# A graph-attention layer over 64 batches: the two bias products placed on 32-row quarters of the array, beside the first two outer products

### Which function is being tuned?

```python
def layer(x, adj, W, b, w_src, w_dst, H_w, H_b):
    f = relu(layernorm(x))
    h = einsum('bnd,ade->bane', f, W)              # 12 heads of 32
    th = tanh(h)
    attn = (th @ w_src) + swapaxes(th @ w_dst, 2, 3)
    attn = where(attn >= 0, attn, 0.2 * attn)
    attn = softmax(where(~adj, -999.0, attn), axis=-1)
    out = elu(heads_side_by_side(attn @ h + b))
    gate = sigmoid(f @ H_w.T + H_b)
    return x + gate * out + (1 - gate) * f
```

### Which lines change?

The bias of the gate now lies in rows 64 to 66 of one table of 128 rows, the bias of the heads in rows 96 to 98, and each product uses only its own 32 rows (64 to 95, 96 to 127) instead of all 128. The first two outer products behind them use rows 0 to 31 and 32 to 63, as before. The table is filled by six small DMAs instead of three, and they are issued behind the transposing DMA of batch 0 instead of ahead of it.

```diff
--- before.py
+++ after.py
@@ -49,6 +49,8 @@
 NK = 4 * H
 EXW = NK + 1
 BR = P // 2
+G_ROW = 64
+V_ROW = 96
 BC = D // BR
 W_, Q_, R_, U_ = (slice(i * H, (i + 1) * H) for i in range(4))
 WS = 64.0
@@ -88,7 +90,7 @@
         bias = sb("bias", [P, BC])
         bias_rest = sb("bias_rest", [P, BC])
         bias_part = sb("bias_part", [P, 3, BC], BF16)
-        bias_tab = sb("bias_tab", [P, 2, D], BF16)
+        bias_tab = sb("bias_tab", [P, D], BF16)
         dst_w = sb("dst_w", [P, KC])
         src_w = sb("src_w", [P, KC])
         warm = sb("warm", [P, 1])
@@ -258,9 +260,6 @@
             sp.dma_start(adj_in[:, 0:DG, :], a_v[0]).then_inc(adj_here[0], 16)
             sp.wait_ge(shifts_split, 1)
             sp.dma_start(shifts_tab[0:3, :], shifts_part[:, :, :]).then_inc(shifts_here, 16)
-            sp.wait_ge(bias_step, 5)
-            for j in range(3):
-                sp.dma_start(bias_tab[j:j + 1, :, :], bias_part[:, j, :]).then_inc(bias_tab_here, 16)
             def transpose_h(n):
 
                 sp.wait_ge(lo_ready, n + 1)
@@ -268,8 +267,19 @@
                 sp.dma_start_transpose(hT[:, n % 3, :, :].rearrange("p t (c i) -> p (t c) i", c=KC),
                                        h_half[:, n % 2, :, :].rearrange("p t d -> p (t d)")).then_inc(hT_here[n % 3], 16)
 
+            def place_biases():
+
+                sp.wait_ge(bias_step, 5)
+                for w in range(2):
+                    for j in range(3):
+                        row = G_ROW + 32 * w + j
+                        sp.dma_start(bias_tab[row:row + 1, :], bias_part[w * BR:w * BR + BR, j, :])\
+                            .then_inc(bias_tab_here, 16)
+
             for n in range(NB):
                 transpose_h(n)
+                if n == 0:
+                    place_biases()
                 if n in (0, 2, 6):
                     q = (1, 2, 3)[(0, 2, 6).index(n)]
                     load(q, q % 2, (q + 1) * DG)
@@ -504,7 +514,7 @@
             dve.memset(dst_cols[:, :], 0.0)
             dve.memset(src_cols[:, :], 0.0).then_inc(zeroed, 1)
             dve.memset(shifts_tab[:, :], 0.0)
-            dve.memset(bias_tab[:, :, :], 0.0)
+            dve.memset(bias_tab[:, :], 0.0)
             dve.memset(plus_one[0:BR, :], 0.0)
             dve.memset(plus_one[BR:P, :], 1.0)
             dve.memset(ones_bf[:, :], 1.0)
@@ -817,9 +827,10 @@
                     for c in range(KC):
                         pe.matmul(g, lo[c], W_hi[:, 1, c, :], start=False, stop=False)
                     if n == 0:
-                        pe.wait_ge(bias_tab_here, 3 * 16)
-                    pe.matmul(g, ones_bf[:, :], bias_tab[:, 0, :], start=False, stop=True).then_inc(gate_made, 1)
-                    pe.matmul(hv, ones_bf[:, :], bias_tab[:, 1, :], start=False, stop=True,
+                        pe.wait_ge(bias_tab_here, 6 * 16)
+                    pe.matmul(g, ones_bf[G_ROW:G_ROW + 32, :], bias_tab[G_ROW:G_ROW + 32, :], start=False, stop=True)\
+                        .then_inc(gate_made, 1)
+                    pe.matmul(hv, ones_bf[V_ROW:V_ROW + 32, :], bias_tab[V_ROW:V_ROW + 32, :], start=False, stop=True,
                               skip_group_check=True).then_inc(hvb_made, 1)
                     first_outer(km + 1, 0)
                     first_outer(km + 1, 1)
```

### What did one profiled run look like?

The page is one execution under the profiler, slowest core; times in us unless marked ns, Lnnn a source line. Parts: engine busy times, 40 slices in busy tenths (PEclk is TensorE's granted clock), DMA queues, the critical chain, the costliest instruction groups (busy, mean ns, idle before and its releaser), DMA issues. The chain is left out here.

```text
span 495.9 us, 12719 instructions
## 1 busy us (share of the span) xinstructions
PE 476.1 (96%) x4010; PEld 373.7 (75%) x4010; DVE 394.4 (80%) x874; ACT 312.7 (63%) x904; POOL 378.9 (76%) x781
## 2 busy tenths in 40 slices
PE   4889999999999999999999999999999999999993
PEld 2557788778877887788778877887788788878762
DVE  6527888888898888888988888888888888986674
ACT  4566676667666666676676667766766676666420
POOL 4545778888888888898888888988888888885434
PEclk9789999999999999999999999999999999999998
DMA  5551404417172442617162350717144161312021
GB/s 166 116 102 34 99 18 96 104 26 157 33 165 34 121 63 52 133 31 166 34 160 23 82 117 19 166 33 161 27 106 87 34 150 34 97 34 81 3 79 49
DMA packets 78874, 40.81 MB, mean 82 GB/s; under 512 B 61655, under 2 KB 78808, under 8 KB 78808
## 3 DMA queue, kind: packets, MB, share of 16 engines
q1 hardware_dynamic: 77846, 39.99, 35.9%
q10 hardware_dynamic: 962, 0.01, 0.1%
HBM read 14.82 MB, written 12.58 MB: 55 GB/s over the span
## 5 line engine op out<-in xcount | busy, mean ns | idle before, releaser
L720 PEld LDWEIGHTS ps_o<-uhv,Ew 128*128 128x128 f32 x1536 | 234.4, 194 | 2.8 <-issue 2.1
L720 PE MATMUL ps_o<-uhv,Ew 128*128 128x33 f32 x1536 | 230.8, 235 | 0.7 <-DVE f L581 0.5
L565 DVE SCALAR_TENSOR_TENSOR Ew<-ps_X,adj_m 128x384 f32<-128x384 f32 x256 | 128.8, 543 | 1.9 <-PE ps_X L696 1.9
L416 ACT ACTIVATE th<-ps_hv 128x384 f32<-128x384 f32 x64 | 31.4, 490 | 96.3 <-PE ps_hv L791 96.3
L360 POOL TENSOR_TENSOR o_sb<-f,xh 128x384 f32<-128x384 f32 x64 | 63.8, 997 | 15.5 <-DVE f L598 15.5
L344 POOL TENSOR_TENSOR f<-f,h 128x384 f32<-128x384 f32 x64 | 64.0, 1001 | 9.4 <-ACT h L433 4.8
L763 PE MATMUL ps_hv<-W_hi,hT 128*128 128x384 f16 x192 | 63.0, 328 | 6.5 <-DMA hT<-h_half 6.5
L364 POOL TENSOR_TENSOR xh<-x_in,h 128x384 f32<-128x384 f32 x64 | 63.9, 999 | 3.3 <-ACT h L433 3.3
L669 DVE TENSOR_TENSOR h_half<-h,h_half 128x384 f16<-128x384 f32 x64 | 58.1, 907 | 10.3 <-ACT h_half L438 10.3
L747 PE MATMUL ps_g<-W_hi,hT 128*128 128x384 f16 x192 | 63.7, 332 | 0.0
L754 PE MATMUL ps_g<-W_lo,hT 128*128 128x384 f16 x192 | 63.6, 331 | 0.0
(11 more groups left out here) (98 smaller groups left out, 1030.3 us busy)
## 6 DMA issues: line engine op xcount, KB each, us to landing
x_in<-x SPq DMA_DIRECT2D x15, 768.0 KB, 6.4
out<-o_sb SPq DMA_DIRECT2D x15, 768.0 KB, 4.8
adj_in<-adjT SPq DMA_DIRECT2D x16, 64.0 KB, 7.3
hT<-h_half SPq DMA_TRANSPOSE x64, 2.8
out<-o_sb SPq DMA_DIRECT2D x4, 192.0 KB, 1.9
W_sb<-W SPq DMA_DIRECT2D x1, 576.0 KB, 4.0
x_in<-x SPq DMA_DIRECT2D x1, 576.0 KB, 5.4
W_sb<-HwT SPq DMA_DIRECT2D x1, 576.0 KB, 6.7
```

Source lines behind the costliest of these rows:

```text
L565: dve.scalar_tensor_tensor(out=Ew[:, u, :].rearrange("p (a i) -> p a i", a=UG), in0=ps_X[u % 2][:, 0:UG * P].rearrange("p (a i) -> p a i", ...
L720: last = pe.matmul(ps_o[:, cols], Ew[:, u, pos * P:(pos + 1) * P], uhv[:, k % RING, cols], start=True, stop=True)
```

### How long did it take before?

| reading | value |
|---|---|
| median of 3 runs | 496.9 us (496.89 to 497.81) |
| the profiled execution, its own time | 498.02 us |
| its span | 495.9 us |
| mean granted TensorE clock | 0.986 |
| PE busy | 476.1 us, 96% |
| PEld (weight loads) busy | 373.7 us, 75% |
| DVE busy | 394.4 us, 80% |
| POOL busy | 378.9 us, 76% |
| ACT busy | 312.7 us, 63% |

### What was expected?

TensorE was taken as the fullest engine in the steady part, also waiting for VectorE every second slot. Of 64 x 0.3 = 19 us, half was counted, about 10 us, giving 487 us, range 477 to 497.

### Faster or slower?

The kernel now needs 3.6% less time.

The changed kernel takes 479.44 us (median of 4 runs, 478.78 to 479.99) against 497.36 us for the kernel before (median of 4): a ratio of 0.9637, 95% interval 0.9615 to 0.966. That is 17.9 us less.

A forecast was written before the change was run, and what follows sets the result against it.

The forecast's parts named there:

- The size of the saving in PE: Bias and outer products on TensorE: all four take about 0.38 us, giving back 0.3 us a slot, 19 us in all.
- What lies on the path: Slots without mask work pass the 0.3 us; in the others VectorE's Ew may hold PE; half of 19 us counted.
- may slip in ahead of xh: In mask-work slots, VectorE's h_half is ready earlier and may precede POOL's xh; no separate size given.
- strongest case against: h_half held behind two POOL operations, six DMAs delaying early loads: nothing gained, 499 us; slower was given 0.10.
- Taking the six small DMAs as nothing: At the kernel's start, the six small bias DMAs overlap other set-up and count as nothing.

### Why the change gave more than was predicted

**The main cause.** The kernel became 17.9 us faster (497.36 to 479.44) because four TensorE products of 384 columns, each on its own 32 of the 128 rows (a row quarter), start together. Two full bias products and two side-by-side outer products had taken 0.68 us from the first bias to the next full product; now the four start within 0.01 us and 0.27 us pass, plus a gap of 0.1 us ahead of them that had been part of the 0.68. With both biases put on the same quarter as the first outer product, still 32 rows each, they follow each other at 0.17 us and the kernel takes 497.55 us, no different from before. With only one bias moved it takes 491.17 us.

**The size of the saving in PE: right, a little low.** The forecast was 0.38 us for the four and 0.30 us gained a slot, 19 us in all. Measured was 0.32 us a slot. Cleanest are pairs of slots in which no VectorE instruction holds PE up: 14.10 us with no bias moved (read where GpSimd's xh addition was made to wait for h_half in the kernel before), 13.78 us with one moved, 13.46 us with both, which is 0.16 us for each bias in each slot.

**The gap between the forms.** Going from full products to 32-row products cost 0.1 us once on entering (0.26 us from one start to the next instead of 0.16) and about as much on leaving (0.27 us). The Trainium skill, page "TensorEngine Tiling (Array Packing)", section "Key Properties", says that a change of tiling mode drains the engine while tiles run in parallel. The trace agrees with the second, by four starts within 0.01 us. The gap of 0.1 us fits the first, though no run tells a drain from another cost of the change of form. The gap was paid before the change too, for the outer products, so the biases joined without a new one.

**What lies on the path: this step failed.** The prediction counted on half of the 19 us, about 10 us and 487 us in time, because in every second slot PE waited for VectorE's Ew, the masked attention weights. They came behind h_half, VectorE's subtraction for the low half of h, which took 1.31 us instead of 0.55 because it started while GpSimd's addition xh = x + h was under way and ended only behind it. This is called the hold below. It was read rightly, and 479.44 us lies inside the stated 477 to 497, but near its fast end. The mis-sized term was the share of the saving that it would take: half was assumed, and it was worked out from no row. After the change h_half is held for 1.40 us in nine of the 28 pairs between slots 4 and 60 (pair of 14.00 us), and in the others, but for the first, it takes 0.55 to 0.64 us and the pair 13.46 to 13.51. The average pair is 382.25 / 28 = 13.65 us against 14.23, 0.58 us less, so nine tenths of the 0.64 that PE offers came through and not half. Even a pair with the hold is 0.23 us shorter than the pair before. The hold had already cost 0.13 us in each pair before (14.23 - 14.10), and costs 0.19 us in the average pair now (13.65 - 13.46), so most of it was no new loss.

**Why the hold mostly went away.** GpSimd runs two additions back to back, o_sb (the output) and xh, 1.0 us each. Before the change h_half started 0.1 us after xh had begun, and had to wait for its end. Now PE ends the attention of the slot earlier relative to GpSimd, VectorE no longer waits so long for it (1.10 to 1.29 us instead of 1.38 ahead of its reciprocal), and h_half starts while o_sb still runs. It gets in when o_sb ends, takes 0.64 us with its short wait, and xh is the one that waits (1.32 us instead of 1.00). The relation drifts from pair to pair: h_half starts 0.18 us ahead of the start of xh, in the next pair 0.01 to 0.14 us ahead, and in the third up to 0.02 us behind it; that pair loses 0.5 us, and the one behind it shows the 0.18 us again. The prediction had named this way ("may slip in ahead of xh") and priced it too low. Its strongest case against, an h_half that waits for both GpSimd additions in a row, did not come: none took longer than 1.41 us. The Trainium skill, page "SBUF — State Buffer", section "Who interferes with whom", states the rule: a VectorE instruction with two SBUF inputs and a GpSimd instruction that reads SBUF exclude each other for the whole instruction, and the order of issue decides who blocks. The traces agree in both directions, 1.40 us for h_half in the one order and 1.32 us for xh in the other.

**That the hold is the cause of the rest** was tested: with xh made to wait for h_half in the changed kernel, no steady h_half is longer than 0.65 us, the pairs are 13.50 us and the kernel takes 476.36 us instead of 479.44. The same wait in the kernel before gave nothing (498.93 against 497.86 us), since h_half was then held by o_sb in the other slot, 0.06 us behind its start. So what a hold costs is not always had back by removing it; the next GpSimd addition can take its place.

**The start.** Taking the six small DMAs as nothing was right for the time as measured: with them ahead of the first transposing DMA, where the kernel before had its three, the changed kernel took 479.07 us. In the trace the order is worth 1.1 us by the third slot, which that execution regained by meeting the hold less often. Whether the order caused this or the executions of one kernel differ in it is not shown, so a difference of a microsecond between two of these kernels is not to be read as the worth of one edit.

### What carries over to other kernels?

Small-contraction products that stand next to each other in the order of TensorE are worth placing on different row quarters: here each 384-column product that joined a group of two was free, 0.16 us less. The four products here write four different PSUM banks; no run tried two of them in one bank. Before halving a gain for a wait that "also" binds, look at when the waiting instruction is issued relative to the one that holds it; where the distance is a tenth of a microsecond, as here, the shift that the change brings can decide whether the hold comes at all. Ordering the two engines by a semaphore gave 3 us in the changed kernel and nothing in the one before, so check first which instruction the freed one meets next.

### What did the runs show that was not expected?

With both biases on the quarter of the first outer product, an outer product record starts at 259.51 us, ahead of the head bias at 259.68 that precedes it in the program, and the same order stands in all 61 slots that have such a group. Since the first outer product shares its quarter with the biases, it must be the second one, on rows 32 to 63: if so, a product on a free quarter did not wait here for products ahead of it that waited for theirs. That it was the second is inferred, since the record does not name its rows.

The steady state can have a period of several pairs (13.50, 13.46, 14.00) although the program repeats every pair. It was three pairs in the profiled execution of the changed kernel and four in that of the kernel with its six small DMAs moved ahead; one execution each does not show that the move was the cause.
